# Last group of masks, last pair's tail, and the phase borders of an attention, FFN and routing kernel: where each piece of work is placed

### Which function is being tuned?

```python
x = x + autocorrelation(layernorm(x), ctx, ctx)            # phase 1, L0_xattn
x = x + lora_ffn(layernorm(x), W, b, A, B, gate_w, gate_b)  # phase 2, L0_ffn
x = x + channel_attention(layernorm(x), ctx, ...)           # L1_xattn, over 16 batches, C = 256 tokens, L = 2048 features
x = x + experts(layernorm(x), ...)                          # L1_ffn, top 8 of 64

def channel_attention(x, channel_map, conv_w, bn_gamma, bn_beta):
    # k = 154 of the 256 tokens with the largest context, for every feature and batch
    mask[b, top_k(channel_map[b, :, l], k), l] = 1.0
    crucial_features, subcrucial_features = mask * x, (1 - mask) * x
    c_max, c_avg = max(crucial_features), mean(crucial_features) * (C / k)
    s_max, s_avg = max(subcrucial_features), mean(subcrucial_features) * (C / (C - k))
    A_S1 = sigmoid(relu(batch_norm(conv1d([c_max, c_avg]))))
    A_S2 = sigmoid(relu(batch_norm(conv1d([s_max, s_avg]))))
    return crucial_features * A_S1 + subcrucial_features * A_S2
```

### Which lines change?

Four things. The mask pipeline runs two groups (8 steps) ahead: in the first pair the steps 0 to 7 each hold two mask steps, from then on each step holds one, of the same pair or the next, and the last mask is made in step 11 of the last pair. In the last pair each output tile is taken in its own step (before, the last three in step 12), the last chunk's squares are taken tile by tile on ScalarE and summed by TensorE without a fold on VectorE, and VectorE scales the last pair's tiles straight out of PSUM, interleaved with their features. The masks' and rows' stores of the last pair are issued ahead of the sums, and the check's flag is computed at the end of the FFN phase. The gates are computed at the head of the experts phase in buffers that it already has (`ost`, `up`, `po`), their constants having been loaded at the end of the FFN phase, while SyncE loads the experts' constants, masks and first tiles.

The diff, cut to its core (the work of the old gates phase is moved unchanged into the new one):

```diff
         SUMS3 = {7: 0, 9: 1, 13: 2, 15: 3}
...
 
+        def mask_steps(i, s, u, o):
+
+            if first(i) and o < AHEAD:
+                return (i, s, u, 2 * o), (i, s, u, 2 * o + 1)
+            if o < KT - AHEAD:
+                return (i, s, u, o + AHEAD),
+            if not is_last(i) or o < KT - AHEAD + GT:
+                return (i + 1, 1 - s, u + s, o - AHEAD),
+            return ()
...
-            pairs(sp, pair, lambda i, s, u: None)
+
+            def tail(i, s, u):
+                cw, gm, bt, ident_g = gate_tiles
+                sp.dma_start(cw[:], conv_w.rearrange("a c k -> (a c k)").partition_broadcast(P)).then_inc(gate_in, 16)
+                sp.dma_start(gm[:], gamma.partition_broadcast(P)).then_inc(gate_in, 16)
+                sp.dma_start(bt[:], beta.partition_broadcast(P)).then_inc(gate_in, 16)
+                sp.dma_start(ident_g[:], ident_d).then_inc(gate_in, 16)
+                sp.wait_ge(flag_ok, 1)
+                again.append(sp.value_load(flag[0:1, 0:1], min_val=0, max_val=P))
...
-                    step(i, s, o)
+                    if o == 12 and not is_last(i):
+                        low_part(i + 1, 1 - s)
+                    norm3(i, 1 - s, o)
+                    for im, _, _, om in mask_steps(i, s, u, o):
+                        if (om >= GT or not first(im)) and om % GT >= 2:
+                            load_next(im, om)
...
                     mm = pe.matmul(ps_r[:, q:q + 1], red3[:, q * P:(q + 1) * P], ones[:, 0:1], start=True, stop=True)
+                mm.then_inc(st3_mm, 1)
+
+            def last_stats3():
+
+                pe.wait_ge(r2_ok, NPAIR)
+                pe.wait_ge(part_ok, NCH * NPAIR - 1)
+                for q in range(QT):
+                    pe.matmul(ps_r[:, q:q + 1], red3[:, q * P:(q + 1) * P], ones[:, 0:1], start=q == 0, stop=False)
+                for k in range(CK):
+                    pe.wait_ge(sq_ok, NCH * NPAIR - 1 + k + 1)
+                    for q in range(QT):
+                        mm = pe.matmul(ps_r[:, q:q + 1], sq[:, k, q * P:(q + 1) * P], ones[:, 0:1], start=False, stop=k == CK - 1 and q == QT - 1)
                 mm.then_inc(st3_mm, 1)
 
...
             def tail(i, s, u):
-                stats3(i)
+                pe.wait_ge(bad_ok, 2 * NPAIR)
+                pe.wait_ge(arhs_ok, 2 * NPAIR)
+                pe.matmul(ps_g[0:1, 0:1], ones[:, 0:1], bad[:], start=True, stop=True).then_inc(flag_mm, 1)
+                last_stats3()
                 rows3_(i)
...
                     high(i + 1, 1 - s, 16 * (u + s + 1))
-                if r in (1, 2):
-                    count(i, q, 2 * r - 1)
+                for im, _, _, om in masked[:1]:
+                    mask_first(im, om)
                 if not first(i) and FEAT <= o < FEAT + KT // 2:
                     sums(i, 1 - s, o - FEAT)
-                if r == 0:
-                    g = NGRP * i + q
-                    if not isinstance(g, int) or g >= 2:
-                        act.wait_ge(off_ok, len(MOVES) * (g - 1))
-                    act.wait_ge(bn_ok, GU * (g + 1))
...
+                    mask_first(im, om)
+                    mask_second(im, om)
 
             def pair(i, s, u):
                 for o in range(OT):
                     step(i, s, u, o)
 
             def tail(i, s, u):
-                for o in range(FEAT + KT // 2):
-                    trail(i, 1 - s, o)
-                    if o >= FEAT:
-                        sums(i, 1 - s, o - FEAT)
-                stores(i, 1 - s)
+                act.wait_ge(part_ok, NCH * NPAIR - 1)
+                for k in range(CK):
+                    act.wait_ge(x2_ok, OT * NPAIR - CK + k + 1)
+                    act.activation(sq[:, k, :], xr[1 - s][:, KT - CK + k, :], ACT.Square).then_inc(sq_ok, 1)
+                deviation3(i)
+                store_masks(i, 1 - s)
+                store_rows(i, 1 - s)
+                for o in range(KT // 2):
+                    sums(i, 1 - s, o)
+                    if o < KT // 2 - 2 and o % 2:
...
+                if o == GT - 1:
+                    check_masks(i)
...
-                q, r = o // GT, o % GT
+                masked = mask_steps(i, s, u, o)
                 if not first(i):
                     trail(i, 1 - s, u, o)
-                if r == 0:
-                    moments(i, q)
-                if o <= 12:
+                for im, sm, um, om in masked[:1]:
+                    mask_begin(im, om)
+                if o <= 12 or is_last(i):
                     take(i, s, o)
                 if o == 14 and not is_last(i):
                     variance2(i + 1)
-                if r in (1, 2):
-                    move_guess(i, q, 2 * r - 1)
+                for im, sm, um, om in masked[:1]:
+                    mask_first(im, om)
                 if not is_last(i) and o == 12:
                     low_parts(i + 1, 1 - s)
-                if r == 0:
-                    first_guess(i, q)
-                if o == 12:
+                for im, sm, um, om in masked[:1]:
+                    mask_guess(im, om)
+                if o == 12 and not is_last(i):
                     for last in range(13, OT):
                         take(i, s, last)
-                if o >= GT or not first(i):
-                    mask_step(i, s, u, o)
+                for im, sm, um, om in masked[:1]:
+                    mask_step(im, sm, um, om)
                 if o == 14 and not is_last(i):
                     tokens(i + 1, 1 - s)
-                if o == GT - 1 and not first(i):
-                    check_masks(i)
-                if o in SUMS3:
-                    c = SUMS3[o]
-                    chunk_sums(i, c)
-                if r < 2:
-                    move_guess(i, q, 2 * r)
+                if is_last(i) and o == 12:
+                    chunk_sums(i, 2)
+                elif o in SUMS3 and not (is_last(i) and o > 12):
+                    chunk_sums(i, SUMS3[o])
+                for im, sm, um, om in masked[:1]:
+                    mask_second(im, om)
+                for im, sm, um, om in masked[1:]:
+                    mask_begin(im, om)
+                    mask_first(im, om)
+                    mask_guess(im, om)
+                    mask_step(im, sm, um, om)
+                    mask_second(im, om)
 
             def pair(i, s, u):
                 for o in range(OT):
                     step(i, s, u, o)
 
+            def last_scale(h):
+
+                if h:
+                    dve.wait_ge(xn3_ok, 2 * NCH * (NPAIR - 1) + h)
+                v = xr[1][:, 2 * h:2 * h + 2, :]
+                dve.tensor_tensor(v, v, ps_r[:].unsqueeze(1).broadcast_to([P, 2, T]), ALU.mult).then_inc(xn3_ok, 1)
+
             def tail(i, s, u):
-                for o in range(FEAT + KT // 2):
-                    trail(i, 1 - s, u, o)
-                    if o < GT:
-                        mask_step(i, s, u, o)
-                check_masks(i)
+                dve.wait_ge(flag_mm, 1)
+                dve.tensor_copy(flag[:], ps_g[0:1, 0:1]).then_inc(flag_ok, 1)
+                dve.wait_ge(flag_ok, 1)
+                again.append(dve.value_load(flag[0:1, 0:1], min_val=0, max_val=P))
+                norm3(i)
+                dve.wait_ge(rb3_mm, NPAIR)
+                last_scale(0)
+                last_scale(1)
+                for h in range(KT // 2):
+                    if h + 2 < KT // 2:
+                        last_scale(h + 2)
+                    for n in range(4 * h, 4 * h + 4, 2):
+                        features(i, 1 - s, n)
             low_parts(0, 0)
             setup()
             variance2(0)
...
         top = sb("top_e", [P, 8])
...
+        ones, eps = sb("ones3", [P, P]), sb("eps3", [P, 1])
...
+        PAD = TAPS // 2
+        assert NB * G == P
+        flat = lambda v: v[:].rearrange("p k t -> p (k t)")
+        fy = flat(ost[0])[:, 0:8 * P].rearrange("p (q h b g) -> p q h b g", q=4, h=2, b=NB)
+        z = flat(ost[0])[:, 8 * P:8 * P + 2 * W].rearrange("p (c w) -> p c w", c=2)
+        zz = flat(ost[0])[:, 8 * P + 2 * W:8 * P + 3 * W]
+        shift = flat(ost[2])[:, 0:2 * P].rearrange("p (e w) -> p e w", e=2)
+        y = flat(ost[1])[:, 0:4 * (W + 2 * PAD)].rearrange("p (q w) -> p q w", q=4)
+        zs, mu, var, rs = sb("z_sum", [P, 2]), sb("z_mu", [P, 2]), sb("z_var", [P, 2]), sb("z_rs", [P, 2])
+        yt = up[:].rearrange("p k (a w) -> p (k a) w", w=W)
+        halo = po[0][:, 0:8 * PAD].rearrange("p (e q w) -> p e q w", e=2, q=4)
+        tot = po[1][:, 0:4]
+        back = po[2][:].rearrange("p (c h w) -> p c h w", c=2, h=2)
         raw = rw_ps[:, 0:QT * A].rearrange("p (q e) -> p q e", q=QT)
...
                 sp.dma_start(s3[s][:], rows3[1:2, bass.ds(i, 1), :].rearrange("r a t -> r (a t)")).then_inc(s3_in[s], 16)
-            load_masks(0, 0)
+            sp.dma_start(shift, shift_d).then_inc(shift_in, 16)
             sp.dma_start(rt[:, :, 0:E], routerT.rearrange("(k p) e -> p k e", p=P)).then_inc(k_in, 16)
```

(180 more changed lines are left out.)

189 lines of the change are left out of this document (43 added, 146 removed).

### What did one profiled run look like?

How to read it: one execution, slowest core, us unless ns; L and a number is a source line. 1 busy time by engine, 2 the same in 40 slices (tenths; PEclk the granted TensorE clock), 3 DMA queues, 4 the chain that set the end, 5 groups by cost and what they waited for, 6 DMA issues and landing times. The chain is left out here.

```text
span 3572.4 us, 50603 instructions
## 1 busy us (share of the span) xinstructions
PE 3196.6 (89%) x12834; PEld 1729.7 (48%) x12834; DVE 2712.2 (76%) x7114; ACT 2040.9 (57%) x5462; POOL 1680.3 (47%) x1176
## 2 busy tenths in 40 slices
PE   4999999999999994999999999999999992068887
PEld 2666666666666673444444444444444441023332
DVE  4888888888888883447968787877878697357775
ACT  4565555555555541445757666675757574365551
POOL 5989898889889874002112121212121122025564
PEclk9999999999999997999999999999999996578887
DMA  5544444544444425353737465454747370145542
GB/s 169 162 145 132 142 146 131 148 140 131 146 144 154 128 67 177 88 161 110 209 107 189 140 160 171 154 162 131 201 126 195 105 179 24 65 152 189 212 185 109
DMA packets 266726, 516.69 MB, mean 145 GB/s; under 512 B 35222, under 2 KB 135449, under 8 KB 243497
## 3 DMA queue, kind: packets, MB, share of 16 engines
q1 hardware_dynamic: 232364, 404.23, 36.7%
q10 hardware_dynamic: 23104, 74.10, 7.8%
q0 software_dynamic: 11008, 35.66, 2.9%
HBM read 384.87 MB, written 129.04 MB: 144 GB/s over the span
## 5 line engine op out<-in xcount | busy, mean ns | idle before, releaser
L923 PE MATMUL acc<-xh,wq 128*128 128x512 f16 x4096 | 1204.0, 380 | 73.6 <-ACT xh L1078 35.4
L923 PE MATMUL acc<-xl,wq 128*128 128x512 f16 x2048 | 758.5, 380 | 3.7 <-issue 2.7
L1143 ACT ACTIVATE unused<-ct,minus_guess 128x256 bf16<-128x256 f32 x1024 | 505.3, 494 | 309.3 <-DVE minus_guess L1398 233.5
L923 PEld LDWEIGHTS acc<-xh,wq 128*128 128x128 f16 x4096 | 399.6, 98 | 560.8 <-issue 74.7
L842 POOL DMA_DIRECT2D ct<-ctx_pairs x128 | 70.9, 554 | 916.0 <-DVE mk L1448 902.0
L405 PE MATMUL bu<-m_iz,zf 128*128 128x256 f32 x2048 | 455.0, 380 | 6.6 <-POOL zf L254 6.6
L405 PEld LDWEIGHTS bu<-m_iz,zf 128*128 128x128 f32 x2048 | 390.9, 191 | 89.2 <-issue 39.0
L923 PEld LDWEIGHTS acc<-xl,wq 128*128 128x128 f16 x2048 | 200.6, 98 | 246.5 <-issue 5.0
L857 POOL TENSOR_TENSOR xr<-xr,r 128x1024 f32<-128x1024 f32 x64 | 150.9, 2358 | 280.3 <-ACT r L1115 273.2
L424 PE MATMUL bx<-m_ic,pf 128*128 128x256 f32 x1024 | 238.9, 387 | 5.9 <-POOL pf L254 5.9
L424 PEld LDWEIGHTS bx<-m_ic,pf 128*128 128x128 f32 x1024 | 192.1, 193 | 32.9 <-POOL pf L254 6.7
(11 more groups left out here) (307 smaller groups left out, 6863.9 us busy)
## 6 DMA issues: line engine op xcount, KB each, us to landing
wq<-w_split SPq DMA_DIRECT2D x512, 256.0 KB, 3.2
xn<-x SPq DMA_DIRECT2D x16, 2048.0 KB, 7.5
cx<-ctx SPq DMA_DIRECT2D x64, 512.0 KB, 6.8
xt<-xT SPq DMA_DIRECT2D x64, 512.0 KB, 6.9
x_pairs<-xo SPq DMA_DIRECT2D x64, 512.0 KB, 3.2
ct<-ctx_pairs POOLq DMA_DIRECT2D x128, 256.0 KB, 4.6
xn_pairs<-xr ACTq DMA_DIRECT2D x32, 1024.0 KB, 5.9
x<-xn_pairs SPq DMA_DIRECT2D x32, 1024.0 KB, 7.0
```

Of the source, the lines that this page charges most:

```text
L923: return pe.matmul(acc[b][:], ws[(WQ * o + k // CK) % WR][:, k % CK, a, :], x[:, k, :], start=start, stop=False)
L1143: act.activation(signs[:, u // 2, t] if n == COUNTS - 1 else unused[u % 2][:], ct[k % CR][:, t], ACT.Sign, bias=guess[q % 2][:, u:u + 1], ...
```

### How fast was the old version?

| | before |
|---|---|
| time, median of 3 runs | 3582.02 us (3569.87 to 3585.48) |
| time of the profiled execution | 3574.34 us |
| span in the profile | 3572.4 us |
| TensorE, VectorE, ScalarE, GpSimd busy | 89%, 76%, 57%, 47% |
| last product of the FFN, from the span's start | 2968 us |
| first gates of the experts phase (ScalarE) | 3140 us |

### Did it help?

Run time went down by 1.6%.

The changed kernel took 3523.5 us (median of 4 runs, 3514.75 to 3532.36), against 3581.89 us before: a ratio of 0.9843, 95% interval 0.9805 to 0.9881, or 58 us won. The profiled execution has a span of 3513.2 us, 59.2 us under that of before.

The account below looks back on a forecast made before the run. TensorE was taken to set the FFN's pace, with a serial tail of 172 us behind its last product. Saving 81 us there and losing 33 in the first pair gave 48 us saved: 3534 us, range 3500 to 3562.

Parts of the forecast that it names:

- The tail: From the last FFN product to the experts' first gates: 172 us becomes about 91, 81 saved.
- Last product to the third layernorm's rows: Start of the tail: without the last masks and folds on VectorE, rows come about 8 us behind the product, not 41.
- Rows to the copy of the features: In the tail: 54.5 us becomes about 40, as selection and marking leave and the scale moves to VectorE.
- Copy of the features to the first gate operation: In the tail: old borders and loads of 31 us become about 18, with early stores and one border less.
- The gate operations: In the tail: the gate arithmetic stays at about 25 us.
- the 20 us behind them: End of the tail: a border, loads and the router's row sums vanish beside the gate arithmetic.
- The first pair: Start of the FFN: double mask steps beyond what four PSUM buffers absorb stall TensorE for about 33 us.
- two double steps: First pair, VectorE: 16.55 us of work in two steps grow to about 29, about 35 with exposed counts and context loads.
- TensorE's two steps: First pair: two steps last 23.0 us with TensorE busy throughout, the pace VectorE's double steps were set against.
- the case in which the kernel ends slower: First pair: stalls over 80 us and TensorE at half clock for a while, about 3595 us; chance of slower 0.03.
- The sum: Whole kernel: 81 us saved in the tail less 33 lost in the first pair, 48 us saved.

### Why was the prediction right in its sum and wrong in two terms?

**The main cause of the outcome.** The kernel became 58 us faster because its serial tail behind the last FFN product shrank by 94 us, from 172.6 to 78.5 us in the profiles, while the start of the mask lead cost 45 us in the first pair. The rest of the profiled difference is 11.0 us less in the experts phase, 2.2 less ahead of the FFN's first correction and 2.8 more in the later pairs. What the lead of the masks gains in the tail it loses in the first pair: with the lead taken out the kernel took 3524.0 us, as fast. The net gain is the other 49 us of the tail: about 20 by the early stores, as putting them back showed, about 25 by the merged gates and experts, read from the traces, and some 5 by the rest.

**The tail was predicted to save 81 us; it saved 94.** Point by point:

- Last product to the third layernorm's rows, predicted 8 us instead of 41: it is 7.4 us. With the mask lead removed this stretch was 49.7 us, so the lead alone carries this saving: VectorE takes the last tile at once (0.4 us behind the product) instead of standing in selections.
- Rows to the copy of the features, predicted 40 us instead of 54.5: it is 38.8 us. Before, VectorE stood in selections and marks for the first 16.8 us of this stretch (3009.0 to 3025.8 us).
- Copy of the features to the first gate operation, predicted 18 us instead of 31: it is 5.8 us. This term was mis-sized by 12 us, and with it nearly all of the tail's miss. I took the end of the phase for border and loads that would largely stay. It was one late store: with the rows of 4-byte values stored last the kernel spent 20.9 us from the features to the next phase, with the 1 MB of masks stored last 5.6, with the same row values in 16-byte runs 3.7, and with all stores early 2.0.
- The gate operations, predicted unchanged at about 25 us, took 26.4, and the 20 us behind them (border, loads, router sums) fell to nothing, as forecast. That stretch and the shorter entry into the gates, 9.4 to 3.9 us, are what the merged phase brought: 20.3 and 5.5 us, less the 1.1 that the gates grew by, 24.7 us, read from the two traces. The merge was not undone on the chip.

**The first pair was predicted to lose 33 us; it lost 45.** The mechanism was right: the double mask steps stall TensorE. Steps 0 to 7 hold two mask steps each, VectorE's guesses wait up to 4.1 us for each round of ScalarE's counts, and between them the output tiles are taken late. TensorE's waits for VectorE sum to 35.9 us, close to the 33 forecast. With the lead cut to one group the waits were 9.6 us. With no lead there were none, the granted clock stayed at 1.00, and the first pair took 132.1 us as before.

The sizes within this term were less good. It was forecast that two double steps take VectorE about 35 us, 29 of them work. From the third output tile to the ninth they took 34.5 to 37.5 us, but with 22 to 24 us of work and 12 to 16 of waiting (22.0 busy of the 34.5 us from 1517.6 to 1552.1 us), so waits made up for work that was set too high. TensorE's two steps were set at 23.0 us, which is the length of the window that was read; they are 21.6 us before, and 29.4, 39.2 and 34.6 us after.

What the sum left out is the clock. The granted clock was 1.00 in the whole first pair before. After, it stood at its lower level, 0.50 (1.2 GHz), in five stretches, about 27 us in sum, each during or within 1.2 us behind one of the waits for VectorE; over the 177.4 us this makes 0.92. Behind waits of 3.9 to 10.2 us, two matmuls took 0.78 to 1.04 us instead of 0.60. The same 613 matmuls kept TensorE busy for 141.5 us instead of 132.1, which is the remaining 9.4 of the 45.3 us (45.3 less 35.9). That the lower clock alone made them slower is read from these rows; no run held the clock up while leaving the waits. The Trainium skill's page "TensorE: Matmul & The Clock Gate", section "Part 1: The HAM clock gate", says that the array falls to 1.2 GHz when it idles and returns to 2.4 GHz after being busy; by that rule, the trace agrees. The prediction named the clock only for the case in which the kernel ends slower, not in the sum.

**What the lead as a whole is worth was not seen.** The prediction priced the lead's loss by itself and its gain within the tail, and never set one against the other. Without any lead the kernel took 3524.0 us against 3523.5 with it (ratios to before of 0.9857 and 0.9843, whose intervals overlap): it gives 44.8 us in the tail and takes 45.3 in the first pair. The net gain of the change comes from its other parts. In the tail these are about 20 us for the early stores (20.0, from the kernel with both stores back behind the sums), 24.7 us for the merged gates and experts, and some 5 us for the rest; 94.1 less 44.8, 20.0 and 24.7 is 4.6. The rest takes in the statistics by tile and the scale on VectorE, which were not tried alone.

With one group of lead the first pair lost 13.1 us and the tail was 13.4 us longer than with two, a better balance of the same trade (3510.0 us). Its ratio to before, 0.9819 (0.9773 to 0.9864), overlaps that of the change, 0.9843 (0.9805 to 0.9881), so the times don't show it to be faster.

**The experts phase was forecast unchanged and was 11 us shorter, 421.0 against 432.0 us.** I don't count this as the change's, but the runs don't settle it: the six altered kernels, which run the changed code there, took between 420 and 431 us, all less than the one trace before. The longest stretch, 430.6 us, had a granted clock of 0.83, as before had at 432.0; the changed kernel and the one without a lead, at 421 and 420 us, had 0.85. What sets the clock's share in a given execution stays open.

**The sum.** 81 - 33 = 48 us was forecast; tail and first pair together gave 94.1 - 45.3 = 48.8 us. The two misses, 13 us too little saved in the tail and 12 us too little lost in the first pair, cancelled, and that they did is luck. The measured 58 us lie above by the parts of the program that were taken as fixed.

### What carries over to other kernels?

A software pipeline's lead has to be filled somewhere: price the fill and the drain together, and try the shorter lead, since here two groups paid 45 us at the start for 45 us at the end, and one group paid 13 for 31. At a phase's end look at what lands last, not at how much: scattered 4-byte stores belong ahead of the last compute or into longer runs. Small phases with barriers around them can be folded into the head of the next phase when their arithmetic leaves the load queue idle, as here, where 20 us of loads and sums vanished beside 26 us of gate arithmetic (read from the traces; the fold was not tried alone).

### What did the runs show of the hardware?

With the store of 2 x 512 single 4-byte values issued last, the phase ended 20.9 us after the features, though the DMA rows of the trace show all packets of the store within 3 us of its issue at 3073.6 us (slices of 0.55 us, from 3073 us on; then nothing for the rest of the window):

```profile
DMA  0014200000000000000000000000000000000000
...
DMA packets 1056, 0.00 MB, mean 0 GB/s; under 512 B 1056, under 2 KB 1056, under 8 KB 1056
```

So here the end of the recorded packets and the end of the phase lie some 18 us apart, and a view of DMA activity alone would have called the queue idle. The semaphore events of the same trace tell what was late: the 32 signals that report the two transfers done come from 3080.4 to 3082.3 and from 3090.0 to 3092.9 us, the last of them 1.6 us ahead of the next phase. In runs of 16 bytes the same values were done within 3.7 us. Why the signals come so long after the packets was not found. The Trainium skill's page "DMA: Bandwidth & Descriptors", section "Rules for kernel authors", advises to issue a DMA early, compute, and wait on its semaphore late. The trace agrees: in the changed kernel the same store was issued 39 us ahead of the end of the features. It was no quicker, its last recorded signal coming 20 us behind the issue, at 3041.5 us, but the features ended at 3060.0, and it cost nothing.
